# Attention head with y split in two, and the next head's transposes on other PSUM banks with ScalarE copies

### What is the reference?

```python
w = (x @ W.T).reshape(Bb, Tt, HEAD, DIM_HEAD).transpose(0, 2, 1, 3)
q = _rms_norm(w, g1); k = _rms_norm(w, g2); v = _rms_norm(w, g3)
att = jnp.einsum('bhid,bhjd->bhij', q, k) / sqrt_d
score = jax.nn.softmax(att, axis=-1) + jax.nn.softmax(att, axis=-2)
y = jnp.einsum('bhij,bhjd->bihd', score, v).reshape(Bb, Tt, C)
return y @ W
```

### What was edited?

The combined y loop becomes two: y1 with `vv2` into columns 0 to 1023 of PSUM, and y2 with `vv1` into columns 1024 to 2047. y1 stands before the transpose of the factor row, y2 behind the broadcast of it. The scalings of `vv2` stand ahead of the small VectorE operations, those of `vv1` behind them. Column sums go to PSUM bank 7. The head's transposes use banks 4 and 7 instead of 4 and 5, are copied by ScalarE, and wait for the last readers of these banks instead of the end of the head before. Waits of the first score blocks are added for the PSUM columns that they overwrite.

```diff
-            bank = 4 + (grp % 2)
+            bank = 4 if grp % 2 == 0 else 7
...
-            A("T", tfn, 1, [("V", head_tail_V), ("S", head_tail_S),
-                            ("V", trv[grp % 2])])
+            ws_ = [("S", trv[grp % 2])]
+            if grp % 2 == 1:
+                ws_.append(("V", prev_csV))
+            else:
+                ws_ += [("S", prev_exp15), ("V", prev_vm15)]
+            A("T", tfn, 1, ws_)
             tg = M("T")
-            A("V", lambda v, grp=grp, bank=bank: v.tensor_copy(
+            A("S", lambda s, grp=grp, bank=bank: s.copy(
                 rnT[:, 512 * grp:512 * (grp + 1)],
                 PS[:, bank * 512:(bank + 1) * 512]), 1, [("T", tg)])
-            trv[grp % 2] = M("V")
-        A("V", lambda v: v.tensor_scalar_mul(rnTq[:, :], rnT[:, :], gv[:, 2:3]), 1)
+            trv[grp % 2] = M("S")
+        A("V", lambda v: v.tensor_scalar_mul(rnTq[:, :], rnT[:, :], gv[:, 2:3]),
+          1, [("S", trv[0]), ("S", trv[1])])
...
+                if rb == 0:
+                    war += [("V", head_tail_V)]
+                elif rb == 1:
+                    war += [("V", head_tail_V)]
...
-                    war = [("S", exp_done[7])]
+                    war = [("S", exp_done[7]), ("V", prev_fbcV), ("T", prev_y2T),
+                           ("S", trv[1])]
...
-                        PS[:, jb:jb + 1],
+                        PS[:, 3584 + jb:3584 + jb + 1],
...
-        A("T", csfn, 1, [("S", sem_marks)])
+        A("T", csfn, 1, [("S", semb)])
         tcs = M("T")
-        A("V", lambda v: v.tensor_copy(cs_sb[:, :], PS[:, 0:8]), 1, [("T", tcs)])
+        def vv2fn(v, h=h):
...
+                last = v.tensor_scalar_mul(vv2[:, rb, :],
+                                           rn[:, rb, 128 * h:128 * (h + 1)],
+                                           eMf[:, rb:rb + 1])
+            return last
+        A("V", vv2fn, 1, [("S", semf)])
+        vvv2 = M("V")
+        def y1fn(t, h=h):
+            last = None
+            for rb in range(16):
+                for n in range(2):
+                    last = t.matmul(PS[:, 512 * n:512 * (n + 1)],
+                                    vv2[:, rb, :], Ei[:, rb, 512 * n:512 * (n + 1)],
+                                    start=(rb == 0), stop=(rb == 15))
+            return last
+        A("T", y1fn, 1, [("V", vvv2), ("S", sexp_all)])
+        ty1 = M("T")
+        A("V", lambda v: v.tensor_copy(cs_sb[:, :], PS[:, 3584:3592]), 1,
+          [("T", tcs), ("S", seng)])
...
+        def vv1fn(v, h=h):
...
+                last = v.tensor_scalar_mul(vv1[:, rb, :],
+                                           rn[:, rb, 128 * h:128 * (h + 1)],
+                                           rS[:, rb:rb + 1])
+            return last
+        A("V", vv1fn, 1)
+        vvv1 = M("V")
         def ftfn(t, h=h):
...
-        def vvfn(v, h=h):
...
-                last = v.tensor_scalar_mul(vv1[:, rb, :], src, rS[:, rb:rb + 1])
-                last = v.tensor_scalar_mul(vv2[:, rb, :], src, eMf[:, rb:rb + 1])
...
-        def yfn(t, h=h):
+        def y2fn(t, h=h):
             last = None
             for rb in range(16):
                 for n in range(2):
-                    last = t.matmul(PS[:, 512 + 512 * n:512 + 512 * (n + 1)],
-                                    vv2[:, rb, :], Ei[:, rb, 512 * n:512 * (n + 1)],
-                                    start=(rb == 0), stop=(rb == 15))
-                    last = t.matmul(PS[:, 1536 + 512 * n:1536 + 512 * (n + 1)],
+                    last = t.matmul(PS[:, 1024 + 512 * n:1024 + 512 * (n + 1)],
                                     vv1[:, rb, :], Ei[:, rb, 512 * n:512 * (n + 1)],
                                     start=(rb == 0), stop=(rb == 15))
             return last
-        A("T", yfn, 1, [("V", vvv), ("S", sexp_all)])
-        ty = M("T")
-        A("V", lambda v: v.tensor_tensor(scY1[:, :], PS[:, 512:1536], f_bc[:, :],
-                                         ALU.mult), 1, [("T", ty), ("V", vfbc)])
+        A("T", y2fn, 1, [("V", vvv1)])
+        prev_y2T = M("T")
+        A("V", lambda v: v.tensor_tensor(scY1[:, :], PS[:, 0:1024], f_bc[:, :],
+                                         ALU.mult), 1, [("T", ty1), ("V", prev_fbcV)])
```

More of the change, by code:

```diff
@@ L318, in build @@
     head_tail_S = 0
+    prev_csV = 0
+    prev_fbcV = 0
+    prev_y2T = 0
+    prev_exp15 = 0
+    prev_vm15 = 0
+    trv = [0, 0]
     for h in range(NH):
-        trv = [0, 0]
         for grp in range(4):
-            bank = 4 + (grp % 2)
+            bank = 4 if grp % 2 == 0 else 7
             def tfn(t, h=h, grp=grp, bank=bank):
@@ L370, in build @@
             vm = M("V")
+            if rb == 15:
+                vm15 = vm
             A("S", lambda s, rb=rb, pofs=pofs: s.activation(
@@ L383, in build @@
                                       scale=consts[:, C_NEG1:C_NEG1 + 1]), 1)
+        semb = M("S")
         A("S", lambda s: s.activation(eMf[:, :], nM[:, :], AF.Exp, bias=0.0,
                                       scale=consts[:, C_NEG1:C_NEG1 + 1]), 1)
+        semf = M("S")
         A("S", lambda s: s.activation(eNg[:, :], nM[:, :], AF.Exp, bias=0.0, scale=1.0), 1)
-        sem_marks = M("S")
+        seng = M("S")
         def csfn(t, h=h):
@@ L397, in csfn @@
             return last
-        A("T", csfn, 1, [("S", sem_marks)])
+        A("T", csfn, 1, [("S", semb)])
         tcs = M("T")
-        A("V", lambda v: v.tensor_copy(cs_sb[:, :], PS[:, 0:8]), 1, [("T", tcs)])
+        def vv2fn(v, h=h):
[8 more added lines that the diff above has]
+        def y1fn(t, h=h):
+            last = None
+            for rb in range(16):
+                for n in range(2):
[7 more added lines that the diff above has]
+          [("T", tcs), ("S", seng)])
+        csV = M("V")
         A("V", lambda v: v.tensor_mul(cs_sb[:, :], cs_sb[:, :], eNg[:, 0:8]), 1)
@@ L418, in build @@
         vfrow = M("V")
-        def vvfn(v, h=h):
-            last = None
-            for rb in range(16):
-                src = rn[:, rb, 128 * h:128 * (h + 1)]
-                last = v.tensor_scalar_mul(vv1[:, rb, :], src, rS[:, rb:rb + 1])
-                last = v.tensor_scalar_mul(vv2[:, rb, :], src, eMf[:, rb:rb + 1])
-            return last
-        A("V", vvfn, 1, [("S", sem_marks)])
-        vvv = M("V")
         def fbcfn(t, h=h):
@@ L435, in build @@
         A("V", lambda v: v.tensor_copy(f_bc[:, :], PS[:, 2560:3584]), 1, [("T", tfbc)])
-        vfbc = M("V")
-        def yfn(t, h=h):
+        prev_fbcV = M("V")
+        def y2fn(t, h=h):
             last = None
@@ L447, in yfn @@
             return last
-        A("T", yfn, 1, [("V", vvv), ("S", sexp_all)])
-        ty = M("T")
-        A("V", lambda v: v.tensor_tensor(scY1[:, :], PS[:, 512:1536], f_bc[:, :],
-                                         ALU.mult), 1, [("T", ty), ("V", vfbc)])
-        A("V", lambda v: v.tensor_tensor(scY2[:, :], scY1[:, :], PS[:, 1536:2560],
-                                         ALU.add), 1)
+        A("T", y2fn, 1, [("V", vvv1)])
+        prev_y2T = M("T")
+        A("V", lambda v: v.tensor_tensor(scY1[:, :], PS[:, 0:1024], f_bc[:, :],
+                                         ALU.mult), 1, [("T", ty1), ("V", prev_fbcV)])
+        A("V", lambda v: v.tensor_tensor(scY2[:, :], scY1[:, :], PS[:, 1024:2048],
+                                         ALU.add), 1, [("T", prev_y2T)])
         A("V", lambda v, h=h: v.tensor_scalar_mul(y_st[:, h, :], scY2[:, :],
@@ L457, in build @@
         head_tail_S = M("S")
+        prev_csV = csV
+        prev_exp15 = exp_done[15]
+        prev_vm15 = vm15
         if debug and h == 0:
```

### What did one profiled run look like?

The page is one execution under the profiler, slowest core; times in us unless marked ns, Lnnn a source line. Parts: engine busy times, 40 slices in busy tenths (PEclk is TensorE's granted clock), DMA queues, the critical chain, the costliest instruction groups (busy, mean ns, idle before and its releaser), DMA issues.

```text
span 3609.5 us, 30121 instructions; the slowest of 8 cores (3576.0 to 3609.5 us)
## 1 busy us (share of the span) xinstructions
PE 2587.4 (72%) x11176; PEld 1050.5 (29%) x11176; DVE 779.6 (22%) x1459; ACT 780.5 (22%) x1226; POOL 138.1 (4%) x221
## 2 busy tenths in 40 slices
PE   2778765555565555565789999876677999977675
PEld 0333321111121112121234444322223444432222
DVE  0222233333323333323012222100002222200101
ACT  2544433444333444333000000000000000000000
POOL 0000000000000000000000000011110000001010
PEclk9877765655566565566789999998898999999888
DMA  7111000000000000000533334354544343344544
GB/s 152 40 43 47 1 1 1 0 1 1 1 0 0 1 1 1 1 1 5 107 123 140 140 158 169 117 183 178 209 175 187 145 177 145 140 152 178 206 177 149
DMA packets 56306, 329.21 MB, mean 91 GB/s; under 512 B 4961, under 2 KB 4961, under 8 KB 43873
## 3 DMA queue, kind: packets, MB, share of 16 engines
q0 software_dynamic: 48384, 285.23, 22.6%
q1 hardware_dynamic: 7778, 42.05, 3.2%
HBM read 197.24 MB, written 12.58 MB: 58 GB/s over the span
## 4 chain that ended last, share of the span: by engine, by line
PE 50%; DMA 22%; DVE 11%; ACT 10%; issue 6%; DVEq 0%; ACTq 0%; POOLq 0%; POOL 0%; PEldq 0%; SPq 0%
DMA wdb<-wd_in 18%; PE PS L562 12%; PE PS L568 12%; PE PS L263 8%; ACT Ei L371 5%; PE PS L359 5%; PE PS L441 4%; PE PS L444 4%; PE PS L492 3%; DVE nM L367 2%; ACT escr L376 2%; DMA whT<-wt_in 2%; DVE rnT L335 1%; DVE vv L424 1%; DVE vv L423 1%
## 5 line engine op out<-in xcount | busy, mean ns | idle before, releaser
L626 PE MATMUL PS<-wdb,fuse 128*128 128x512 bf16 x2048 | 537.4, 423 | 258.3 <-DMA wdb<-wd_in 234.1
L359 PE MATMUL PS<-rnT,rnTq 128*128 128x512 bf16 x768 | 354.6, 606 | 249.7 <-ACT Ei L371 110.1
L562 PE MATMUL PS<-xnT_lo,wgb 128*128 128x512 bf16 x2048 | 467.6, 382 | 22.9 <-DVE outs_t L657 19.4
L568 PE MATMUL PS<-xnT_lo,wub 128*128 128x512 bf16 x2048 | 462.9, 379 | 0.0
L371 ACT ACTIVATE Ei<-PS,nM 128x1024 bf16<-128x1024 f32 x256 | 285.0, 1113 | 718.4 <-DVE nM L367 706.1
L626 PEld LDWEIGHTS PS<-wdb,fuse 128*128 128x128 bf16 x2048 | 210.1, 106 | 585.7 <-issue 416.6
L562 PEld LDWEIGHTS PS<-xnT_lo,wgb 128*128 128x128 bf16 x2048 | 201.4, 98 | 269.7 <-issue 31.2
L568 PEld LDWEIGHTS PS<-xnT_lo,wub 128*128 128x128 bf16 x2048 | 200.4, 98 | 241.6
L441 PE MATMUL PS<-Ei,vv 128*128 128x512 bf16 x512 | 216.8, 423 | 70.3 <-DVE vv L424 70.3
L367 DVE TENSOR_REDUCE nM<-PS 128x1 f32<-128x512 f32 x256 | 177.1, 692 | 413.4 <-PE PS L359 410.9
L581 ACT ACTIVATE guscr<-PS,sgv 128x512 f32<-128x512 f32 x128 | 87.9, 687 | 797.7 <-PE PS L568 797.7
(11 more groups left out here) (86 smaller groups left out, 1381.7 us busy)
## 6 DMA issues: line engine op xcount, KB each, us to landing
wdb<-wd_in POOLq DMA_DIRECT2D x128, 1024.0 KB, 5.3
wgb<-wg_in POOLq DMA_DIRECT2D x32, 2048.0 KB, 7.5
wub<-wu_in POOLq DMA_DIRECT2D x32, 2048.0 KB, 12.1
x_t<-x_in SPq DMA_DIRECT2D x16, 1024.0 KB, 5.9
whT<-wt_in POOLq DMA_DIRECT2D x8, 1024.0 KB, 15.7
xr_t<-x_in SPq DMA_DIRECT2D x8, 1024.0 KB, 6.7
out<-outs_t SPq DMA_DIRECT2D x8, 1024.0 KB, 4.1
ws_lo<-ws_in POOLq DMA_DIRECT2D x4, 1024.0 KB, 12.1
```

Source lines behind the costliest of these rows:

```text
L359: last = t.matmul(PS[:, pofs + 512 * n: pofs + 512 * (n + 1)], rnTq[:, 128 * rb:128 * (rb + 1)], rnT[:, 512 * n:512 * (n + 1)], start=True ...
L562: last = t.matmul(PS[:, pg:pg + 512], wgb[wbi][:, k, 128 * ib:128 * (ib + 1)], xnT_lo[:, k, 512 * sp:512 * (sp + 1)], start=(k == 0), stop ...
L568: last = t.matmul(PS[:, pu:pu + 512], wub[wbi][:, k, 128 * ib:128 * (ib + 1)], xnT_lo[:, k, 512 * sp:512 * (sp + 1)], start=(k == 0), stop ...
L626: last = t.matmul(PS[:, pofs + 512 * n:pofs + 512 * (n + 1)], fuse[:, ic, 256 * tp + 128 * tb2:256 * tp + 128 * (tb2 + 1)], wdb[wbi][:, u, ...
```

### What were the times without the change?

| | |
|---|---|
| time, median of 2 (range) | 3604.57 us (3598.39 to 3610.75) |
| the profiled execution's own time | 3610.99 us |
| its span on the slowest core (core 3) | 3609.5 us |
| spans of the 8 cores | 3576.0 to 3609.5 us |
| TensorE matmul busy | 2587.4 us (72%) |
| VectorE busy | 779.6 us (22%) |
| ScalarE busy | 780.5 us (22%) |
| mean granted TensorE clock, core 3 | 0.798 of full speed |
| granted clock from 900 to 1000 us, in the heads | 0.61 |

### What did the forecast say?

Each of sixteen heads was taken as one chain without overlap to its neighbours. Savings of 7.2 us up to y2's end and 4.0 at the seam, less about one, gave 10.2 x 16 = 163 us: 3441 us, range 3412 to 3490.

### What happened to the run time?

The kernel now needs 4.6% less time.

The changed kernel takes 3446.3 us in the median against 3613.5 us for the kernel before in the same rounds; the ratio is 0.954, with a 95% interval of 0.950 to 0.957. That is about 167 us less. The ratio leaves out two slower executions of each kernel (3845 and 3871 us before, 3483 and 3660 us after); the others take 3609.4 and 3441.9 us in the mean, 167.5 us apart. The profiled execution took 3434.6 us, its slowest core (core 1) 3433.0 us.

A forecast was written before the change was run, and what follows sets the result against it.

The forecast's parts named there:

- y1 starts when the 16 `vv2` scalings are done: Start of y in each head: only 16 scalings, about 2.7 us, stand ahead, so y1 can start near 980.3.
- y1 takes 9.1 us: First y loop of each head: its 32 matmuls begin at the slow pace of 0.43 us, ending at 989.4.
- 2.8 us for transpose, copy and broadcast: Between y1 and y2: transpose 0.8, frow copy 1.2 with handoffs, broadcast 0.6 us; TensorE mostly waits.
- y2 takes 6.9 us if the clock stays up: Second y loop of each head: 32 matmuls at 0.215 us, from 992.2 to 999.1, where before it was 1006.3.
- one microsecond a head taken off: Deduction from the 11.2 us saved a head, because y2 may partly rerun at the slow pace after the gap.
- The seam shrinks from 8.4 to 4.4 us: Last y product to next head's scores: transposes run beside scY2 and y_st, with four ScalarE copies; 4.0 us saved.
- The way to no gain: Both y loops: all 64 matmuls stay slow, 27.5 us instead of 16.4; time near 3603 us; within 2% given 0.06.
- the score loop, taken as untouched: Score loop of each head, chained from TensorE to VectorE to ScalarE: claimed to be untouched by the change.
- the 112 us expected of it: Heads' stage with the y split and old seam: about 7.0 of 10.2 us a head stay saved, stage near 1134 us.

### Why was the prediction right?

The time fell by 167 us in the median (3613.5 to 3446.3 us, ratio 0.954), where 163 us were forecast; the heads' stage alone (first score matmul to first matmul of the output projection, mean of the eight cores) fell by 163.2 us, 10.2 us in each of sixteen heads. **The main cause is that two stretches in which TensorE waited for VectorE in every head are now short or filled with its work**: y1 needs only the earlier `vv2` scalings and fills the wait for the factor row and the `vv1` scalings, and at the seam (from the last y matmul to the next head's first score matmul) the next head's transposes run beside the last VectorE operations. With the y split alone and the old seam the stage fell by 95.5 us, with the seam alone by 63.8 us; together 159.3 of 163.2 us. In TensorE's own waits on one core 162.3 us are gone (70.3 for the scalings, 56.4 for the head's last VectorE operation, 35.6 for the chain ahead of the factor row's transpose) and 22.7 us are new; that the first figure is so near the stage's gain is chance, since other terms, such as the longer y, move it too.

Point by point:

- *y1 starts when the 16 `vv2` scalings are done, some 2.4 us behind the old start of the column sums.* It starts 3.72 us behind the last exponentials' `eMb`, where y before started 13.2 us behind it. Right within 0.2 us. Both parts of this count: with y1 moved back behind the broadcast, but the scalings in the new order, the stage was 48.0 us longer than after the change, and still 51.4 us shorter than with the seam alone, some 38 us of that from the earlier start.
- *y1 takes 9.1 us, since it begins at the slow pace.* Mean 9.44 us, 8.34 to 10.81 by when the clock rose. Close.
- *2.8 us for transpose, copy and broadcast.* 2.7 us. Right.
- *y2 takes 6.9 us if the clock stays up, with one microsecond a head taken off in case it does not.* This was the least sure term. It takes 8.13 us in the mean: in 59 of 96 heads the clock fell to 1.2 GHz as it began or within 1.3 us behind that, and four more ran it whole at 0.81 of full speed. The reason for the fall was shown: with matmuls put into the 1.5 us in which TensorE waited for VectorE's copy of the factor row (frow), y2 took 7.01 us in every head read and the stage was 22.7 us shorter. The deduction of 1.0 us should have been 1.2 us.
- *The seam shrinks from 8.4 to 4.4 us with ScalarE copies of 0.585 us.* Counted from the last y matmul's end it shrank from 8.6 to 4.04 us, with copies of 0.586 us: 4.5 us saved where 4.0 were forecast. The page "PSUM — Partial Sum Buffer" of the Trainium skill (section "Specifications (TRN2)") says that ScalarE and VectorE can read PSUM in parallel at full rate as long as their banks differ. This trace agrees: the sum into scY2 took 1.22 us beside these copies and 1.22 us before, and the banks (4 and 7 for the copies, 0 to 3 for y) are apart.
- *The way to no gain: shorter bursts with a gap keep all 64 y matmuls at 0.43 us.* It did not come about, though a part of it did. y1 and y2 together take 17.6 us, where the combined loop took 16.2 us in the head read before: the split pays some 1.3 us a head, most of it for a second slow start. The two paces are those that the page "TensorE: Matmul & The Clock Gate" of the Trainium skill gives in "Wait — 56ns, not 53.3ns?" for 512 columns, 426.7 ns at 1.2 GHz and 215.7 ns at 2.4 GHz, and the traces agree with 0.43 and 0.215 us.

That the sum came out at 10.2 us a head exactly is partly luck: y1 was 0.3 us, the start 0.2 us and y2 0.2 us dearer, while the seam gave 0.5 us more than reckoned and the score loop, taken as untouched, 0.3 us.

### What carries over to other kernels?

Where TensorE waits in every round for a chain of small operations, look for a product that needs none of them, put its inputs first in the other engine's queue and the product itself into the wait; here moving y1 into the wait was worth 3.0 us a head (48 us in sixteen) on top of the 2.4 us that the order of VectorE's scalings brought. Sum such a change by the chain's own rows, and then ask for each new burst of matmuls at which clock it starts: a pause of 1.5 us ahead of y2, already counted in the sum, cost another 1.1 us in the mean in the burst behind it, and seven throwaway matmuls took that back (8.13 to 7.01 us).

### What did the runs show of the hardware that was not expected?

- In the head shown the clock falls not while TensorE idles but when the next burst begins: it is still granted in full in the 1.5 us of the wait and in the 0.6 us of the broadcast, and falls to 1.2 GHz at 985.5 us, with y2's first matmuls. y2 then ran slowly for about 3.5 us.
- How long y1 stays slow differs from head to head, and the price of the wait with it: with the wait ahead of y2 left idle, a y1 of up to 9.42 us was followed by a y2 of 7.01 us in 33 of 33 heads, a y1 of 9.73 us or more by one of over 8.6 us in 57 of 57 (six heads at 0.81 left out). y1 took between 8.34 and 10.81 us with the same work ahead of it, and the same pattern of slow and quick heads turns up on cores 1, 2 and 7 (8.3 us in the fourth, tenth and thirteenth head, 9.7 to 10.0 us in the others). With the old seam nearly all heads were slow ones (mean y1 9.87 us, y2 8.65 us), which makes up 15 of the 16.5 us by which the split alone fell short of the 112 us expected of it.
- On cores 4 and 5 of the changed kernel's profiled execution the trace grants a third value, 0.81, in the seventh to ninth heads (on core 5 from 970.93 to 981.17 us, for one). Four y2 loops there ran whole at it and took 8.51 us in place of 7.01 us. The other five profiled executions show no such value in the heads; what brings it is open.
